# A decoder layer in two token blocks: block 0 goes ahead of block 1 from the head variances on, with block 1's front between block 0's softmax tiles

**Profile.** How to read it: one execution, slowest core, us unless ns; L and a number is a source line. 1 busy time by engine, 2 the same in 40 slices (tenths; PEclk the granted TensorE clock), 3 DMA queues, 4 the chain that set the end, 5 groups by cost and what they waited for, 6 DMA issues and landing times.

```text
span 101.8 us, 3100 instructions; the slowest of 8 cores (99.5 to 101.8 us)
## 1 busy us (share of the span) xinstructions
PE 78.8 (77%) x1314; PEld 68.7 (67%) x1314; DVE 78.3 (77%) x130; ACT 58.6 (58%) x106; POOL 30.9 (30%) x38
## 2 busy tenths in 40 slices
PE   0009997999999997578746997799589897999900
PEld 0009996999896875365635966687479796999900
DVE  3927899996662558675968999999995778689871
ACT  5054225799889698738497852640893946266000
POOL 7700435079998000505000000000000489620040
PEclk9999999999999999999999999999999999999995
DMA  1999899810009800000000000000000000000113
GB/s 33 230 232 337 272 322 313 300 54 6 0 13 331 293 8 6 0 0 6 0 0 0 6 0 6 0 0 6 0 0 6 0 6 0 0 0 0 46 57 103
DMA packets 4764, 7.63 MB, mean 75 GB/s; under 512 B 1168, under 2 KB 2704, under 8 KB 4496
## 3 DMA queue, kind: packets, MB, share of 16 engines
q1 hardware_dynamic: 4608, 7.19, 23.0%
q10 hardware_dynamic: 144, 0.26, 0.8%
HBM read 6.92 MB, written 0.52 MB: 73 GB/s over the span
## 4 chain that ended last, share of the span: by engine, by line
PE 46%; DVE 33%; ACT 6%; DMA 6%; issue 5%; POOLq 1%; POOL 1%; DVEq 0%; ACTq 0%
DVE heads_a L991 8%; DVE e_max L980 8%; PE big L276 7%; PE pair L420 6%; DMA xT_in<-in_xt 6%; PE pair L276 5%; PE pair L543 5%; PE pair L289 4%; PE big L289 4%; PE big L451 2%; PE big L343 2%; PE pair L358 2%; DVE heads_b L884 2%; PE pair L374 2%; ACT T_hi L620 2%
## 5 line engine op out<-in xcount | busy, mean ns | idle before, releaser
L1176 POOL TENSOR_TENSOR w_lo<-q_par,w_hi 128x512 fp32r<-128x512 f32 x2 | 3.0, 1530 | 32.8 <-ACT w_hi L620 32.8
L742 ACT ACTIVATE heads_b<-pair 128x512 f32<-128x512 f32 x16 | 8.6, 590 | 4.5 <-PE pair L467 4.5
L980 DVE TENSOR_REDUCE e_max<-big 128x16 f32<-128x1024 f32 x8 | 9.7, 1214 | 1.4 <-PE big L451 1.4
L467 PE MATMUL pair<-ident,heads_a 128*128 128x128 f32 x64 | 8.7, 279 | 2.0 <-DVE heads_a L991 1.2
L991 DVE TENSOR_TENSOR heads_a<-big,e_max 128x1024 f32<-128x1024 f32 x8 | 9.8, 1225 | 0.3
L467 PEld LDWEIGHTS pair<-ident,heads_a 128*128 128x128 f32 x64 | 6.8, 140 | 4.1 <-issue 4.1
L289 PE MATMUL big<-T_hi,w_hi 128*128 128x256 f32 x8 | 2.4, 398 | 7.7 <-ACT w_hi L620 7.7
L543 PE MATMUL pair<-w2q,w_lo 128*128 128x256 f32 x32 | 8.2, 292 | 0.0
L543 PE MATMUL pair<-w2q,w_hi 128*128 128x256 f32 x32 | 7.9, 282 | 0.0
L289 PEld LDWEIGHTS big<-T_hi,w_hi 128*128 128x128 f32 x8 | 1.9, 290 | 7.6 <-ACT T_hi L620 7.6
L486 PE MATMUL pair<-heads_b,vx_bd 128*32 128x64 f32 x256 | 5.4, 220 | 2.1 <-ACT heads_b L742 2.1
(11 more groups left out here) (149 smaller groups left out, 238.3 us busy)
## 6 DMA issues: line engine op xcount, KB each, us to landing
w_raw<-in_w SPq DMA_DIRECT2D x2, 1024.0 KB, 7.7
xT_in<-in_xt SPq DMA_DIRECT2D x2, 256.0 KB, 6.1
decay<-in_c_decay SPq DMA_DIRECT2D x1, 512.0 KB, 7.8
cT_in<-in_ct SPq DMA_DIRECT2D x2, 256.0 KB, 6.2
x_in<-in_x SPq DMA_DIRECT2D x2, 256.0 KB, 9.5
out<-x_b SPq DMA_DIRECT2D x4, 128.0 KB, 1.7
heads_a<-in_wqk ACTq DMA_DIRECT2D x1, 256.0 KB, 5.8
heads_a<-in_wqk SPq DMA_DIRECT2D x1, 256.0 KB, 6.0
```

Of the source, the lines that this page charges most:

```text
L467: mm = eng.transpose(turn_bank[r % 2][:, q // 2, q % 2 * P:(q % 2 + 1) * P], flat[:, (4 * r + q) * P:(4 * r + q + 1) * P], ident[:, :])
L742: eng.activation(pT[i % 2][:, r, :, :, :].rearrange("p a b c -> p (a b c)"), turn_bank[r % 2].rearrange("p a b -> p (a b)"), ACT.Exp, scal ...
L980: eng.tensor_reduce(e_max[n][:, heads], score_rows(half), AX.X, ALU.max).then_inc(S["xm"], 1)
```

**Starting point.**

| | before |
|---|---|
| median of three runs | 104.36 us |
| the profiled execution's own time | 103.84 us |
| its span on the slowest core | 101.8 us |
| spans of the eight cores | 99.5 to 101.8 us |
| TensorE busy (PE) | 78.8 us, 77% |
| VectorE busy (DVE) | 78.3 us, 77% |
| ScalarE busy (ACT) | 58.6 us, 58% |
| GpSimd busy (POOL) | 30.9 us, 30% |
| chain that ended last | PE 46%, DVE 33%, ACT 6%, DMA 6%, issue 5% |
| granted TensorE clock, mean of the profiled core | 0.990 |

**Computes.**

```python
x = _layernorm(x + retention(x, W_Q, W_K, W_V, W_G, W_O, gn_weight, gn_bias))
x = _layernorm(x + grouped_attention(x, ctx, Wq, Wk, Wv, Wfc, bfc))
x = _layernorm(x + ternary_ffn(x, w1, b1, w2, b2))

# retention: 16 heads of 16, sequences of 64
ret = einsum('bnsd,bntd->bnst', xpos(Q), xpos(K)) * D      # decay mask, no softmax
Y = einsum('bnst,bntv->bnsv', ret, V)
Yn = (Y - mean) / sqrt(var + 1e-5) * gn_weight + gn_bias   # per head
return silu(X @ W_G) * Yn @ W_O

# grouped_attention: 32 query heads of 8, 8 groups of keys and values from ctx
attn = softmax(qh @ kh.T / sqrt(8))
return (attn @ vh) @ Wfc.T + bfc

# ternary_ffn: D_FF = 1024
w_q = sign(w) * (abs(w) >= 0.7 * mean(abs(w)))             # w1 and w2
return gelu(x @ w1_q.T + b1) @ w2_q.T + b2
```

**Modification.** The lists of TensorE, ScalarE, VectorE and GpSimd are put in a new order from the variances to the first feed-forward steps. Block 0 is taken through its variances, norm, transposes and queries first; block 1's output projection, context keys, norm, transposes and queries follow, between the parts of block 0's two softmax tiles. Some steps are cut in two (`prob_values` by c, `weight_means` and `thresholds` by weight). PSUM areas change: block 0's context keys go to `row_bank`, block 1's to `mix_bank`, the context values to bank 2 of `big`, the spread values to `banks[0][0]`, and `norm_sum(1, 1, 1)` reads `row_bank`. The arithmetic is the same.

```diff
-        key_bank = [banks[0][0], big[:, 1, :, :]]
+        key_bank, value_bank, spread_bank = [row_bank, mix_bank], big[:, 2, 0, :], banks[0][0]
...
             def ctx_keys(n):
                 done(eng, "cTl", n)
                 if n == 0:
-                    done(eng, "gp", 0)
+                    done(eng, "gp", 1)
                 else:
-                    tile_done(eng, "rm", 1, 1)
-                eng.wait_ge(S["w_late"], 2)
+                    done(eng, "yg", 1)
+                eng.wait_ge(S["w_late"], 1)
...
             def cross_scores(n, t):
                 i = TP * n + t
                 done(eng, "qx", n)
                 done(eng, "kx_sb", n)
                 if i == 0:
-                    done(eng, "kx_sb", 1)
-                    eng.wait_ge(S["vbd"], 2)
+                    done(eng, "vx_sb", 0)
                 else:
                     eng.wait_ge(S["xd"], 2 * i)
...
# TensorE's list
             ret_values(0, 0)
             ret_values(0, 1)
+            ret_scores(1)
+            variances(0)
             ctx_keys(0)
-            ret_scores(1)
+            ret_values(1, 0)
+            ret_values(1, 1)
+            ret_out(0)
             ctx_values()
-            ret_values(1, 0)
-            variances(0)
-            ret_values(1, 1)
+            x1_transposes(0)
+            variances(1)
+            cross_queries(0)
+            value_spread()
+            cross_scores(0, 0)
+            ret_out(1)
             ctx_keys(1)
-            variances(1)
-            ret_out(0)
-            value_spread()
-            ret_out(1)
-            x1_transposes(0)
-            cross_queries(0)
-            x1_transposes(1)
-            cross_scores(0, 0)
-            cross_queries(1)
             shift_transposes(0, 0, 0)
             shift_transposes(0, 0, 1)
             cross_scores(0, 1)
             shift_transposes(0, 0, 2)
             shift_transposes(0, 0, 3)
-            prob_values(0, 0)
+            weight_means(0)
+            x1_transposes(1)
+            prob_values(0, 0, 0)
+            cross_queries(1)
+            prob_values(0, 0, 1)
+            cross_scores(1, 0)
             shift_transposes(0, 1, 0)
             shift_transposes(0, 1, 1)
-            weight_means()
-            cross_scores(1, 0)
...
             cross_out(0)
-            prob_values(1, 0)
+            prob_values(1, 0, 0)
             shift_transposes(1, 1, 0)
             shift_transposes(1, 1, 1)
+            prob_values(1, 0, 1)
+            x2_transposes(0)
             shift_transposes(1, 1, 2)
             shift_transposes(1, 1, 3)
-            x2_transposes(0)
-            prob_values(1, 1)
             feed_forward(0, 0)
+            prob_values(1, 1, 0)
+            prob_values(1, 1, 1)
             feed_forward(0, 1)
+            feed_forward(0, 2)
             cross_out(1)
-            feed_forward(0, 2)
...
# ScalarE's list
             input_high("cT", 0)
+            eng.preload_act_table_set("natural_log_exp_and_others")
+            squares(0)
             input_high("cT", 1)
-            squares(0)
-            eng.preload_act_table_set("natural_log_exp_and_others")
+            head_logs(0)
+            head_rstd(0)
             cross_keys(0, 0)
             cross_keys(0, 1)
+            squares(1)
+            weight_signs(0)
+            norm_rstd(0, 1)
             cross_values()
-            weight_signs(0)
-            head_logs(0)
-            head_rstd(0)
-            squares(1)
-            cross_keys(1, 0)
+            high_part("x1T", 0)
             head_logs(1)
             head_rstd(1)
+            cross_queries(0)
+            cross_values_spread(0)
+            cross_values_spread(1)
+            weight_sizes(0)
+            cross_keys(1, 0)
+            exponent(0, 0, 0)
+            exponent(0, 0, 1)
             cross_keys(1, 1)
...
# VectorE's list
             gated(0)
             decayed(1, 0)
             decayed(1, 1)
             normed(0)
-            gated(1)
+            input_low("cT", 1)
             norm_sum(0, 1, 0)
             norm_stats(0, 1, 0)
-            normed(1)
             norm_sum(0, 1, 1)
             norm_stats(0, 1, 1)
             norm_moments(0, 1, 0)
             norm_moments(0, 1, 1)
+            gated(1)
             norm_apply(0, 1, 0)
             norm_apply(0, 1, 1)
+            low_part("x1T", 0)
+            normed(1)
+            softmax_max(0, 0, 0)
+            softmax_shift(0, 0, 0)
+            softmax_max(0, 0, 1)
+            softmax_shift(0, 0, 1)
             norm_sum(1, 1, 0)
             norm_sum(1, 1, 1)
-            low_part("x1T", 0)
             norm_stats(1, 1, 0)
             norm_stats(1, 1, 1)
             norm_moments(1, 1, 0)
             norm_moments(1, 1, 1)
+            softmax_max(0, 1, 0)
+            thresholds(0)
             norm_apply(1, 1, 0)
             norm_apply(1, 1, 1)
+            softmax_shift(0, 1, 0)
             low_part("x1T", 1)
-            softmax_max(0, 0, 0)
...
             softmax_max(0, 1, 1)
             softmax_shift(0, 1, 1)
+            ternary(0, 0)
             normalize(0, 0)
-            thresholds()
-            ternary(0, 0)
             softmax_max(1, 0, 0)
...
# GpSimd's list
             key_sum(0)
+            key_sum(1)
+            gate_times_norm(0)
+            cross_key_low()
+            gate_times_bias(0)
             cross_query_low()
-            key_sum(1)
-            cross_key_low()
-            gate_times_norm(0)
             gate_times_norm(1)
-            gate_times_bias(0)
             gate_times_bias(1)
```

More of the change, by code:

```diff
@@ L370, in variances @@
                 if n == 0:
+                    done(eng, "gp", 0)
+                else:
                     done(eng, "kx_sb", 0)
-                else:
-                    done(eng, "vx_sb", 0)
                 eng.matmul(banks[n][0].rearrange("p c n -> p (c n)"), head_mean[:, :],
@@ L388, in ctx_values @@
                 landed(eng, "kv_in")
-                done(eng, "gp", 1)
+                tile_done(eng, "rm", 1, 1)
                 for n in range(NB):
@@ L394, in ctx_values, with weight_means @@
                         at = (n * TP + t) * XG * XD
-                        mm = split_product(row_bank[:, 0, at:at + XG * XD],
+                        mm = split_product(value_bank[:, at:at + XG * XD],
                                            [(cT_in[n][:, kc, toks], kv_raw[:, 1, kc, :]) for kc in range(KC)])
                 mm.then_inc(S["vx_ps"], 1)
-            def weight_means():
+            def weight_means(k):
                 eng.wait_ge(S["w_zero"], 1)
-                eng.wait_ge(S["w_abs"], 2)
-                done(eng, "qx", 1)
-                eng.matmul(row_bank[:, 0, 0:2], all_mean[:, :], abs_sum[:, :], start=True, stop=True)\
+                eng.wait_ge(S["w_abs"], k + 1)
+                if k == 0:
+                    tile_done(eng, "a1", 1, 1)
+                else:
+                    done(eng, "qx", 1)
+                eng.matmul(row_bank[:, 0, k:k + 1], all_mean[:, :], abs_sum[:, k:k + 1], start=True, stop=True)\
                    .then_inc(S["w_abs_all"], 1)
@@ L410, in value_spread @@
                 done(eng, "vx_sb", 0)
-                tile_done(eng, "rm", 1, 1)
+                done(eng, "x1Tl", 0)
                 for s in range(2):
-                    mm = eng.matmul(big[:, 3, s, :], pick[:, s, :], vx[:, :], start=True, stop=True)
+                    mm = eng.matmul(spread_bank[:, s, :], pick[:, s, :], vx[:, :], start=True, stop=True)
                 mm.then_inc(S["vd"], 1)
@@ L425, in ret_out @@
                 done(eng, "z", n)
-                out_rows(n, lambda t: banks[n][t][:, 0, :], lambda t, kc: y_g[n][:, kc, t * P:(t + 1) * P], wo_sb, "o1")
+                out_rows(n, lambda t: banks[0][t][:, 0, :] if n == 0 else row_bank[:, t, :], lambda t, kc: y_g[n][:, kc, t * P:(t + 1) * P], wo_sb, "o1")
             def x1_transposes(n):
                 landed(eng, "ident_in")
+                if n == 1:
+                    eng.wait_ge(S["w_thr"], 1)
                 transposes(x1[n], banks[n][0], "x1T", n, "x1d")
@@ L433, in cross_queries @@
                 done(eng, "x1Tl", n)
-                eng.wait_ge(S["w_late"], 1)
+                eng.wait_ge(S["w_late"], 2)
                 project(WXQ, T_hi[n], T_lo[n], banks[0][1] if n == 0 else row_bank, "xq")
@@ L462, in shift_transposes @@
                     eng.wait_ge(S["xp"], 4 * i + r - 1)
+                elif r == 0:
+                    eng.wait_ge(S["vbd"], 2)
                 else:
@@ L469, in shift_transposes, with prob_values @@
                 mm.then_inc(S["xt"], 1)
-            def prob_values(n, t):
+            def prob_values(n, t, c):
                 i = TP * n + t
[L474 to L480, removed]
-                o, p = mix_bank, pT[i % 2]
[L482 to L489, removed]
+                if c == 0:
+                    landed(eng, "ones_in")
+                    if i == 0:
```

(81 more changed lines are left out.)

**Forecast.** VectorE was to set the pace from 47.6 to 66.5 us, then a chain mostly of TensorE. 5.6 - 3.2 + 1.4 = 3.8 us, less a little for waits, gave 104.36 - 3.4 = about 101.0 us, range 99.2 to 103.3.

**Effect.** Slower: a run takes 5.1% more time than it did.

The changed kernel takes 110.02 us (median of four runs, 109.72 to 110.28) against 104.54 us before in the same comparison: a ratio of 1.051, 95% interval 1.042 to 1.061. The prediction was 101.0 us. Ratios and intervals leave out executions in which the cores of one die were over 1% longer at a lower granted clock, or that lie over 1.5% above the fastest of the same kernel.

A forecast was written before the change was run, and what follows sets the result against it.

The forecast's parts named there:

- The sum: Whole kernel: 5.6 - 3.2 + 1.4 = 3.8 us lead at the last score tile, trimmed to 3.4 us at the end.
- VectorE paces from the first softmax half, TensorE has slack: From 47.6 to 66.5 us: VectorE's softmax halves of about 1.2 us follow one another while TensorE waits for subtractions.
- Block 0's lead up to the first maximum: Ahead of the softmax: filled idle holes let the first maximum start near 42.0 instead of 47.63 us, 5.6 us earlier.
- Given back between the softmax tiles: Between softmax halves: about 3.2 us of block 1's VectorE work is added, covering a 1.36 us wait.
- steps that wait in order: Between 41 and 62 us: TensorE, nearly full with some 20.5 us of work, costs a little of the lead.
- What follows keeps the lead: After the last score tile: same work in nearly the same order, mostly on TensorE, so 104.36 - 3.4 us.
- The way to the other side: Block 1's late norm holds back TensorE's list, eats the lead, adds about 1 us: 105.4 us; chance of slower 0.08.

**Why the prediction was wrong.**

**The main cause.** The new order speeds the work up by about 3%, and a stall of TensorE for want of instructions cost more than that. TensorE's code arrives in 16 KB blocks of 256 instructions, one block ahead. The new order put the fetch of one block behind six loads (1.6 MB) that are issued when block 1's retention scores end. TensorE stood still for 5.06 us on the slowest core (3.1 to 5.1 on the eight). The number that shows it: with 128 instructions of idle matmuls put at the head of the new kernel, which move only the ends of the blocks, it took 101.83 us against 105.02 us for the kernel before; without them 110.02 against 104.54. In the kernel before no block came late (at most 0.17 us), so it had no such wait to lose. With 176 such instructions at the head of the old kernel, order untouched, that one took 110.50 us. With the six loads issued after block 1's retention values instead, the new kernel took 103.64 us against 105.11.

The Trainium skill, "Runtime: NRT & Kernel Launch", section "Instruction fetch mechanics", says that instructions are refilled in blocks of 16 KiB, 256 instructions, and that crossing an end is mostly hidden. The traces agree on the block (16 KB packets, breaks 256 records apart); hidden it was in the kernel before, and not in the changed one.

**The step that failed.** The sum left one term out, and so put it at nothing: it took TensorE's instructions as always at hand and the place of the loads as free. The forecast was a first maximum of the softmax at 42.0 us, 5.6 us earlier than before; in the changed kernel it began at 50.40 us, 2.8 us later than the 47.63 us before. What stood in its place was 5.06 us of waiting for a block of instructions, 1.12 us of waiting for the block before it, and 2.3 us of work at a lower clock.

**How the new order caused it, in two steps.** Retention values and scores are dense in instructions: the 256 ahead of the first break pass in 2.0 us. The new list runs block 0's values straight into block 1's scores, without block 0's context keys between them (12 wide matmul records; with them the 256 ahead of record 699 took 3.5 us in the kernel before). So the block that begins after TensorE's record 699 (its instructions counted in the trace by their start) was not there in time: 1.12 us. With block 0's context keys put back at that place this wait was gone on all cores, and the kernel took 103.61 us. From the moment at which TensorE passed into that block, the next fetch moved 3.0 us later with the loads out of the way (2.98 to 3.09), 5.5 to 7.4 us later in the changed kernel itself, and 0.5 to 2.1 us later in the kernel before. The loads are issued 0.68 us after that same moment in the changed kernel and 0.75 us in the old one: nearly the same, but the fetch now came behind them.

Why the fetch moved later is open. A late block does not always delay the next fetch by so much: after the long stall of the changed kernel the next packet moved 1.3 to 1.6 us after TensorE went on, after late blocks in the old kernel with the loads issued earlier 1.0 to 1.2 us, and in the old kernel with 176 idle instructions 2.2 to 2.8 us. Counted in TensorE's records, the packet moved 62 to 88 records into the block in the kernel before and 67 to 76 in the changed one with the loads later: about the same place in the list, which the new order reaches later, since block 0's context keys now stand ahead of it. No run tells the two apart.

**VectorE paces from the first softmax half, TensorE has slack: right.** In the kernel after, VectorE was busy for 20.09 of the 20.40 us from the first maximum to near the last score tile, TensorE for 17.22. The same stretch, and behind it the one of the lower clock (its bounds and length in us; busy us and count of TensorE's matmuls, TensorE's weight loads, VectorE, ScalarE and GpSimd; granted clock, DMA share, GB/s):

```profile
50.40:70.80 20.40, 17.22 (x344) 14.21 (x351) 20.09 (x26) 16.86 (x28) 1.42 (x2) 1.00 0.01 2
37.25:44.60 7.35, 7.14 (x58) 6.14 (x59) 3.06 (x9) 3.06 (x5) 0.00 (x0) 0.61 0.01 4
```

**Block 0's lead up to the first maximum, forecast as 5.6 us: right in mechanism, and hidden by the stall.** Forecast were the gated product normed near 30.3 us instead of 34.19, the transposes at 36, first scores at 41 and a first maximum at 42.0 us instead of 47.63. Measured in the changed kernel with the 128 idle instructions, which has no stall: 30.10, 36.16, 40.72 and 41.94 us. In the changed kernel itself the maximum began at 50.40 us. The 8.5 us between are 5.1 us of stall, 1.1 us at the earlier break and 2.3 us of slow clock: the granted clock fell from full to half, the lower of its two levels, at 36.2 us, while TensorE stood idle, and rose again at 43.0 us. From 37.25 to 44.60 us its mean was 0.61, and block 0's output projection took 3.78 us instead of 1.96 and the context values 2.36 instead of 1.89.

**Given back between the softmax tiles, forecast as 3.2 - 1.4 = 1.8 us: too small.** Without the stall the last score tile started at 62.26 us against 65.37 before: a lead of 3.1 us, not 3.8. The stretch from first maximum to there grew by 2.6 us (17.74 to 20.32). VectorE's part was 1.4 of it (17.6 to 19.0 us up to the last subtraction ahead of that tile). But the tile then started 1.3 us behind this subtraction, and 0.1 us in the kernel before: value products, a weight mean and transposes stood ahead of it in TensorE's list. The forecast had taken off 0.4 us for steps that wait in order. Its reason, a TensorE with 20.5 us of work between 41 and 62 us, was off: it was busy for 17.81 us.

**"What follows keeps the lead": wrong by 1.0 us.** From the last score tile to the end it is 37.4 us instead of 36.4. The chain of the faster kernel runs through block 1's last value product, which now stands behind block 0's transposes and first feed-forward part; that this order costs the microsecond is read from the chain and was not tried. By spans, 5.7 - 2.6 - 1.0 = 2.1 us is left (101.8 to 99.7); by medians 3.2 us, which comes close to the 3.4 forecast although two of its terms were off.

**The way to the other side was the wrong one.** The forecast gave slower 8%, by a late norm of block 1 that holds up TensorE's list, and 105.4 us. No such wait decided anything. The page before gave a hint of the real one: its DMA part has a queue of kind instruction with 10 packets of code in the same span, and in the kernel the six loads hang on a semaphore of the very step that was moved.

**What to carry to other kernels.**

When a step is moved in a long unrolled list, ask which loads its semaphore starts, and where the ends of 256 instructions fall in the densest stretches of small matmuls; a fetch of code that lands behind a megabyte of loads can stop the engine for microseconds (3.1 to 5.1 here). An idle time put down to "issue" in the middle of one function's matmuls, with DMA busy, is the sign: list the instruction queue's packets against the engine's count of records. Before an order is judged by its time, shift the ends of the blocks by half a block with idle instructions (counted in the profile, not in the program) or move the loads: here that changed the verdict from 5% slower to 3% faster.

**What was not expected of the hardware.**

- A fetch of code can wait behind data loads: in the changed kernel the packet moved 5.5 to 7.4 us after TensorE had passed into the block before.
- A fetched block was usable 1.36 to 1.44 us after its packet landed (35.89 to 37.25 us and 26.16 to 27.60 us on core 6). Over all late blocks of all cores of the changed kernel it was 1.3 to 1.6 us.
- 176 idle instructions at the head of the old kernel made it 5% longer, 128 made the new one 7% shorter, 352 at the head of the old one made no clear difference (105.69 against 105.23 us), and 256 at the head of the new one changed nothing that could be measured (110.00 against 110.02 us).
- One fp32 matmul of the program is two matmul and two weight-load records, so it fills a block four times as fast as its name suggests: 64 added matmuls raised both counts by 128.
